# Pairwise dots: the last group's row stores start after 252 copied units instead of 248

### Which function is being tuned?

```python
dot = jnp.einsum('bnd,bmd->bnm', x, x)      # x: (16384, 32, 128) f32
iu, ju = jnp.triu_indices(32, k=1)
flat = dot[:, iu, ju]
return flat                                  # (16384, 496)
```

### Which lines change?

GpSimd's last wait asks for 252 copied units in place of 248; the stores behind it are the same. GpSimd's two waits for the row stores' semaphores are gone, and SP has them, ahead of its waits for the whole-unit stores.

```diff
+STORES_BEFORE_END = 4
...
                 sp.dma_start(whole_out[n], whole[:, n, :, :]).then_inc(whole_stored[n], 16)
+            sp.wait_ge(stored[1], (GROUP_TURNS + 1) * HALF * 16)
+            sp.wait_ge(stored[0], (GROUP_TURNS + 1) * HALF * 16)
             for n in range(WHOLE_UNITS):
                 sp.wait_ge(whole_stored[n], 16)
...
-            wait_copied(pool, UNITS - WHOLE_UNITS)
+
+            wait_copied(pool, UNITS - STORES_BEFORE_END)
             store_rows((UNITS - WHOLE_UNITS - UNITS_PER_GROUP) * TILES_PER_UNIT, TILES_PER_GROUP, 0)
-            pool.wait_ge(stored[0], (GROUP_TURNS + 1) * HALF * 16)
-            pool.wait_ge(stored[1], (GROUP_TURNS + 1) * HALF * 16)
```

### What did one profiled run look like?

The page is one execution under the profiler, slowest core; times in us unless marked ns, Lnnn a source line. Parts: engine busy times, 40 slices in busy tenths (PEclk is TensorE's granted clock), DMA queues, the critical chain, the costliest instruction groups (busy, mean ns, idle before and its releaser), DMA issues.

```text
span 724.1 us, 37250 instructions
## 1 busy us (share of the span) xinstructions
PE 535.1 (74%) x16384; PEld 521.4 (72%) x16384; DVE 497.4 (69%) x1008; ACT 416.9 (58%) x1009; POOL 137.9 (19%) x260
## 2 busy tenths in 40 slices
PE   5777777786777876777787676876758777687784
PEld 4777676786766876777777676876758767687774
DVE  3778678586676766768667586776866667676674
ACT  3656556465565655556556475565655556565563
POOL 0220404004040130401304022040220402204012
PEclk9999999999999999989999999999999999999999
DMA  9999999999999999999999999999999999999996
GB/s 369 422 425 429 432 425 427 427 429 427 427 428 426 430 429 426 429 427 429 428 427 429 428 428 429 416 411 429 433 426 403 413 431 432 424 403 422 424 415 232
DMA packets 28075, 303.19 MB, mean 419 GB/s; under 512 B 8352, under 2 KB 8352, under 8 KB 9440
## 3 DMA queue, kind: packets, MB, share of 16 engines
q1 hardware_dynamic: 19872, 270.54, 88.3%
q0 software_dynamic: 8192, 32.53, 11.2%
HBM read 268.44 MB, written 34.60 MB: 418 GB/s over the span
## 4 chain that ended last, share of the span: by engine, by line
DMA 77%; PE 18%; issue 2%; DVE 2%; SPq 1%; DVEq 0%
DMA x<-x_t 77%; PE gram L97 18%; DVE packed L112 1%; DVE packed L114 1%; SPq L159 0%; SPq L165 0%; DVEq L59 0%; DVE whole L112 0%; SPq L166 0%
## 5 line engine op out<-in xcount | busy, mean ns | idle before, releaser
L97 PE MATMUL gram<-x 128*64 128x64 f32 x16384 | 535.1, 229 | 183.8 <-DMA x<-x_t 154.1
L97 PEld LDWEIGHTS gram<-x 128*64 128x64 f32 x16384 | 521.4, 145 | 197.4 <-DVE packed L114 150.2
L112 DVE COPY packed<-gram 32x512 f32<-32x512 f32 x496 | 337.9, 681 | 213.0 <-PE gram L97 205.9
L112 ACT COPY packed<-gram 32x512 f32<-32x512 f32 x496 | 286.1, 577 | 290.4 <-PE gram L97 287.5
L197 POOL DMA_DIRECT2D dots<-packed x256 | 137.7, 538 | 572.8 <-DVE packed L114 524.8
L114 DVE COPY packed<-gram 32x224 f32<-32x224 f32 x496 | 184.0, 371 | 0.0
L114 ACT COPY packed<-gram 32x224 f32<-32x224 f32 x496 | 165.4, 333 | 0.0
L112 DVE COPY whole<-gram 32x512 f32<-32x512 f32 x16 | 10.9, 681 | 10.0 <-PE gram L97 9.8
L112 ACT COPY whole<-gram 32x512 f32<-32x512 f32 x16 | 9.2, 577 | 11.9 <-PE gram L97 11.8
L112 ACT ACT_TABLE_LOAD x1 | 1.3, 1283 | 0.9 <-PEq L218 0.9
L218 POOL MEMSET const-float32-0.0<- 128x1 f32 x1 | 0.1, 93 | 0.4 <-issue 0.4
## 6 DMA issues: line engine op xcount, KB each, us to landing
x<-x_t SPq DMA_DIRECT2D x126, 2048.0 KB, 17.7
dots<-packed POOLq DMA_DIRECT2D x120, 136.0 KB, 10.2
dots<-packed POOLq DMA_DIRECT2D x120, 120.0 KB, 11.7
x<-x_t SPq DMA_DIRECT2D x4, 1024.0 KB, 11.2
whole_dots<-whole SPq DMA_DIRECT2D x8, 256.0 KB, 10.9
dots<-packed POOLq DMA_DIRECT2D x8, 68.0 KB, 10.6
dots<-packed POOLq DMA_DIRECT2D x8, 60.0 KB, 12.0
```

What stands on the lines that cost most here:

```text
L97: last = nc.tensor.matmul(own, x[:, b, cols], x[:, b, cols], start=True, stop=True)
L112: done = copy(to[:, 0:HALF, :, :], dots)
```

### How long did it take before?

| what | us |
|---|---|
| median of 3 runs (725.53 to 725.8) | 725.76 |
| the profiled execution, its time | 725.82 |
| the profiled execution, its span | 724.1 |
| DMA part of the chain that ended last | 77% |
| TensorE matmuls busy | 535.1 |
| VectorE busy | 497.4 |
| ScalarE busy | 416.9 |
| loads, 2048 KB each, issue to landing (median) | 17.7 |
| row stores, 136 and 120 KB, issue to landing (median) | 10.2 and 11.7 |
| whole-unit stores, 256 KB, issue to landing (median) | 10.9 |

### Did it help?

New time over old: 1.005, so close to no change.

The changed kernel takes 729.03 us (median of 5 runs, 728.58 to 729.85) against 725.53 us for the kernel before on the same chip: a ratio of 1.005, 95% interval 1.0039 to 1.0061. It is 3.5 us slower.

What follows compares the result with a forecast made beforehand. The prediction took the kernel's end to be bound by its loads: the last part lands 2.4 us sooner, less 0.2 us for meeting stores, so 2.2 us off 725.8; forecast 723.5 us, range 722.1 to 725.2.

Steps and rivals of the forecast that it cites:

- The loads lose 3.9 us to the row stores and get part of it back: Last two loads: they lose 3.87 us beside row stores; the last part would land near 714.2, 2.4 us sooner.
- The issue of the row stores moves by 6.04 us, to 708.54: Last group's GpSimd stores: issue starts when units 250 and 251 are copied, 6.04 us later, and ends at 717.1.
- The last row store lands 3 to 4.6 us after the end of its issue: Tail: row stores end at 717.1 plus a landing of 3 to 4.6 us, so 720 to 721.7.
- Nothing follows that landing: End of the span: row stores landed at 720 to 721.7, just short of being the new end; no closing time added.
- From the last load to the end of the span are 7.5 us that the change does not touch, plus 0.2 us for stores that meet: Tail after the last load: 7.5 us unchanged, chain ending near 721.7; 0.2 us added for last whole-unit stores meeting row stores.
- The strongest way to the other side: landings stay at 9.1 us because stores pile up in the tail: Tail: last row store lands at 726.2, kernel about 728 us; chance of a slower kernel 0.08.

### Why was the prediction wrong?

The forecast was 723.5 us, faster than before; the kernel took 729.03 us, 3.5 us longer than before. The main cause: the last group's row stores start 9.19 us later, issue one by one for 8.6 us, and then land last of all, at 725.8 us instead of 719.6. With them GpSimd closes at 727.2, behind everything else. With the late start alone, the waits kept with GpSimd, the kernel took 729.99 us; with the moved waits alone it took 725.24 us, as before (725.22). So the start is the cause and the moved waits are not. It costs time because row stores and whole-unit stores then pile up in the tail: with the same late start and half of the row stores' bytes left out, the kernel took 724.62 us.

Point by point:

- *The loads lose 3.9 us to the row stores and get part of it back.* Right, and low. The forecast had the last load landing 2.4 us sooner, since it would still meet the first row stores (there its working slips: 3 us slowed from 4.90 to 7.89 are 4.8 us and not 4.2, which would make it 1.8 us). It landed 3.8 us sooner, at 712.8 instead of 716.6: 15.0 us after its issue, against 15.1 with the row stores left out altogether, so it no longer met them. Loss and gain lay in the last of the sixteen rises of its semaphore: fifteen had come by 707.1 in the kernel before and by 707.3 in the changed one. The last unit was copied 3.1 us sooner, at 717.25 instead of 720.34, because TensorE was still busy with the units ahead of it.
- *The issue of the row stores moves by 6.04 us, to 708.54.* This is the step that failed first. It set the start of the issue in the kernel before, 702.50, against the end of the copies waited for in the changed one, 708.54. But in the kernel before, too, the issue did not start at the end of the copies: those had ended at 699.48, 3.0 us earlier. Copy end to copy end is 9.1 us, and the issue began at 711.69 and ended at 720.28, not 717.1.
- *The last row store lands 3 to 4.6 us after the end of its issue.* No row gave the 3; 4.6 was the shortest landing beside loads. It took 5.6 us (725.84 - 720.28). The loads were gone, but the whole-unit stores were there. With the last four of those left out, the last row store's landing, counted from the start of its issue, fell from 6.1 to 3.4 us; with half of the row stores' bytes left out it fell to 3.1 us. Either cut, about 1 MB, brought the kernel back to the time before (725.84 and 724.62 us).
- *Nothing follows that landing.* Left out of the sum for this chain: GpSimd's drain ended 1.4 us behind the landing, and the span ended at 727.4. The forecast for this chain was 721.7 at most; the gap of 5.7 us is 3.18 of start (720.28 - 717.1), 0.96 of landing (5.56 against 4.6) and 1.56 of closing.
- *From the last load to the end of the span are 7.5 us that the change does not touch, plus 0.2 us for stores that meet.* Wrong as well. The last whole-unit store landed 7.3 us after its issue, at 724.6; before, it took 3.3 us and landed at 723.7. So even this chain, freed by 3.1 us, ended later. With the row stores left out altogether this store took 2.0 us and the kernel 720.98 us, so the load side did hold a gain and the row stores took it back (that run writes 2.09 MB less, so its time is no goal that a move could reach).
- *The strongest way to the other side: landings stay at 9.1 us because stores pile up in the tail.* Its outcome was close (a last row store landing at 726.2, about 728 us), half of it by luck: stores did pile up, but at a landing of 6.1 and not 9.1 us, and the later start, which it did not have, made up the rest.

Starting the row stores after 250 copied units instead of 252 shows where the two chains cross. The last row store is issued at 714.8 and lands 6.7 us later, at 721.5. It is no longer last, but the last whole-unit store, issued 2.1 us sooner than in the kernel before, takes 5.3 us instead of 3.3. The kernel took 725.0 us, the same as before. The bytes are moved, not removed. What the loads gain, the last store loses.

Two pages of the Trainium skill bear on this. The Trainium skill's page "DMA: Bandwidth & Descriptors", in the section "SWDGE vs HWDGE vs iDMA", says that the queues fed by GpSimd's software and those fed by hardware are separate inside each DMA engine, which serves them in turn. The traces fit this, though they do not show the turns: a whole-unit store on SP's queue took 2.0 us without row stores on GpSimd's queue and 7.3 us with them. The Trainium skill's page "Perfetto Trace Analysis", in the section "DMA Instruction — SWDGE (GPSIMD)", says that the recorded end of such a store is the end of writing its descriptors and not of moving its data. The trace agrees that it is not the end of the moving: the last record ended at 720.28, and the data had landed at 725.8.

### What carries over to other kernels?

Follow a moved store through all its steps (the wait, the first issue, the last issue, its landing, the engine's closing) and set like against like: here the first issue of one kernel against the wait of the other lost 3.1 us. Holding stores back to clear the way for the last loads pays only if they still land ahead of the end without holding up what ends the kernel. Here, with the start after 252 units, the DMA engines were 0.49 busy from 706 to 712 us, against 0.83 with the start after 250, and they were busy when the last unit's own store needed them. A low DMA share does not say that a load has landed, either: it was 0.06 from 711 to 712 us, and the last load landed at 712.8. Before such a move, compare the slack of the moved chain with the shift: the row stores had landed some 4 us ahead of the last whole-unit store, and were moved by 9.2 us.

### What did the runs show of the hardware that was not expected?

GpSimd's closing drain depends on its stores. Begun while they were in flight, it ended 1.3 to 1.4 us behind the last landing (in the changed kernel 727.2 behind 725.8; with the start after 250 units 722.8 behind 721.5). Begun after GpSimd had itself waited for them, it took 2.69 us, in the kernel before and with the late start alone. This fits the late start being about 1 us cheaper with the waits left to SP (729.03 us instead of 729.99); the intervals of the two just overlap.

GpSimd's first issue follows the copies that it waits for at very different distances. The timeline of the kernel before, a group inside the loop and the last group's last copy (its issue starts at 702.50):

```profile
655.30 9.25 POOL L197 DMA_DIRECT2D dots<-packed  x16 [35.64 <-DVE packed L114]
655.61 0.68 DVE L112 COPY packed<-gram 32x512 f32<-32x512 f32 x1 [0.98 <-PE gram L97]
...
699.11 0.37 DVE L114 COPY packed<-gram 32x224 f32<-32x224 f32 x1
```

Inside the loop the group's copies end at 655.61 - 0.98 = 654.63 and the issue starts 0.67 us later. The last group, whose stores stand behind the loop, starts 3.0 us after its copies, in the changed kernel 3.1 us. Standing outside the loop is not enough to explain it: the first group of the kernel, whose stores stand ahead of the loop, starts 0.33 us after its last copy:

```profile
31.10 0.37 DVE L114 COPY packed<-gram 32x224 f32<-32x224 f32 x1
...
31.80 8.69 POOL L197 DMA_DIRECT2D dots<-packed  x16 [31.22 <-DVE packed L114]
```

What fills the extra 2.4 us is open.

The sixteenth rise of the loads' semaphores fell behind in the course of the kernel. A load raises its semaphore sixteen times in the trace. Between the fifteenth and the sixteenth rise there were, in the kernel before, 0.4 us for a load that landed near 92 us, 2.7 us near 311 and 6.9 us near 700; near 700 it was 4.6 to 6.6 us in all other runs. For the last load fifteen rises had come by 707.1 in the kernel before and the sixteenth came at 716.6, and it is this one that the last unit waited for. That it is one of the sixteen DMA engines that runs behind is likely, but not shown, and the cause is open.
